# When GpSimd takes up the low halves of the weights in a filter, convolution and linear-layer kernel

## The edit

In GpSimd's program, both calls of `multiply_ramp` now stand ahead of the loop over the weight blocks, and a wait for `k_split` to reach 1 stands between them and the loop. `multiply_ramp(1)` itself is as before: it waits for `k_summed` and `wave_set` of the first group. The arithmetic and all the other engines' programs are as before.

```diff
             multiply_ramp(0)
+            multiply_ramp(1)
+            pool.wait_ge(k_split, 1)
             for n, k in enumerate((*range(W_POOL), BLOCKS)):
-                if k == 2:
-                    multiply_ramp(1)
                 pool.wait_ge(w_hi_set, k + 1)
                 lo, hi = (w_lo[:, k], w_hi[:, k]) if k < BLOCKS else (b_lo[:], b_hi[:])
                 pool.tensor_tensor(lo, w_raw[k], hi.bitcast(F32), ALU.subtract).then_inc(w_lo_set, 1)
```

## What the kernel has to compute

```python
y = irfft(rfft(x * mask, 2 * L) * rfft(filter, 2 * L))[..., :L]
y = (y + x * mask * D) * mask                  # (32, 64, 1024)
out = y @ W.T + b
scores = y @ gate_w.T + gate_b                 # 4 ranks: 8, 16, 32, 64
r = rank of the highest score                  # its weight is 1
result = x + out + (y @ A[:r].T) @ B[:, :r].T
```

## The kernel as it stood

| | before |
| --- | --- |
| time, median of 3 runs | 375.13 us (375.0 to 375.65) |
| time of one profiled execution, its span | 373.6 us |
| TensorE busy (matmuls) | 337.3 us, 90% |
| VectorE busy | 218.0 us, 58% |
| ScalarE busy | 79.3 us, 21% |
| GpSimd busy | 117.4 us, 31% |
| share of TensorE in the chain that ended last | 85% |
| share of VectorE in that chain | 12% |

### Profiler output for the unedited kernel

The page is one execution under the profiler, slowest core; times in us unless marked ns, Lnnn a source line. Parts: engine busy times, 40 slices in busy tenths (PEclk is TensorE's granted clock), DMA queues, the critical chain, the costliest instruction groups (busy, mean ns, idle before and its releaser), DMA issues.

```text
span 373.6 us, 7339 instructions
## 1 busy us (share of the span) xinstructions
PE 337.3 (90%) x2861; PEld 313.1 (84%) x2861; DVE 218.0 (58%) x544; ACT 79.3 (21%) x92; POOL 117.4 (31%) x88
## 2 busy tenths in 40 slices
PE   0033989999999999999999999999999999999996
PEld 0011889898989899998989898999989898989994
DVE  7999995576446634685657536665648543331421
ACT  2925234031222222030312222220302020201000
POOL 3749263234222514052502522160504132221300
PEclk9999999999999999999999999999999999999999
DMA  7908918473818182655629190836446371803011
GB/s 267 404 6 230 378 47 300 148 269 90 312 45 306 59 295 98 198 209 164 232 79 328 32 354 11 281 128 232 162 155 254 97 303 40 298 1 114 2 56 56
DMA packets 31625, 65.78 MB, mean 176 GB/s; under 512 B 6520, under 2 KB 7928, under 8 KB 31608
## 3 DMA queue, kind: packets, MB, share of 16 engines
q1 hardware_dynamic: 31608, 65.55, 50.0%
HBM read 56.07 MB, written 8.68 MB: 173 GB/s over the span
## 4 chain that ended last, share of the span: by engine, by line
PE 85%; DVE 12%; issue 1%; DMA 1%; DVEq 0%
PE lin L543 51%; PE conv L524 25%; PE lin L561 8%; DVE x_lo L745 1%; DVE phase L680 1%; DVE w_lo L752 1%; PE k_sum L503 1%; DVE sm_n L758 1%; DVE whole L678 1%; DVE sm_den L757 1%; DVE x_top L727 1%; DMA rate<-rates 1%; DVE ex_p L608 0%; PE z_turned L554 0%; DVE kern L719 0%
## 5 line engine op out<-in xcount | busy, mean ns | idle before, releaser
L543 PE MATMUL lin<-w_hi,y_hi 128*128 128x364 f32 x384 | 128.5, 335 | 0.0
L543 PE MATMUL lin<-w_lo,y_hi 128*128 128x364 f32 x384 | 126.4, 329 | 0.0
L543 PE MATMUL lin<-w_hi,y_lo 128*128 128x364 f32 x384 | 126.2, 329 | 0.0
L524 PE MATMUL conv<-x_hi,toep 128*128 128x256 f16 (+7 forms) x1024 | 102.0, 227 | 6.7 <-DVE x_lo L745 5.5
L524 PE MATMUL conv<-x_lo,toep 128*128 128x256 f16 (+7 forms) x512 | 95.4, 227 | 0.0
L399 POOL TENSOR_TENSOR y_lo<-y,y_hi 128x1024 fp32r<-128x1024 f32 x16 | 38.7, 2420 | 171.2 <-ACT y_hi L451 171.2
L524 PEld LDWEIGHTS conv<-x_hi,toep 128*128 128x128 f16 x1024 | 79.3, 98 | 12.0 <-DVE x_lo L745 6.4
L543 PEld LDWEIGHTS lin<-w_hi,y_hi 128*128 128x128 f32 x384 | 72.1, 188 | 0.4 <-issue 0.2
L543 PEld LDWEIGHTS lin<-w_lo,y_hi 128*128 128x128 f32 x384 | 72.3, 188 | 0.0
L543 PEld LDWEIGHTS lin<-w_hi,y_lo 128*128 128x128 f32 x384 | 72.2, 188 | 0.0
L608 DVE SCALAR_TENSOR_TENSOR y<-conv,unscale,mask 128x256 f32<-128x256 f32 x64 | 27.9, 479 | 47.9 <-PE conv L524 47.8
(11 more groups left out here) (134 smaller groups left out, 258.1 us busy)
## 6 DMA issues: line engine op xcount, KB each, us to landing
toep<-kernels SPq DMA_DIRECT2D x14, 2048.0 KB, 9.3
xc<-x_cols SPq DMA_DIRECT2D x16, 512.0 KB, 4.2
res<-x_rows SPq DMA_DIRECT2D x16, 512.0 KB, 9.3
out<-res SPq DMA_DIRECT2D x15, 512.0 KB, 2.8
toep<-kernels SPq DMA_DIRECT2D x8, 512.0 KB, 9.3
toep<-weights SPq DMA_DIRECT2D x2, 1092.0 KB, 7.1
w_late<-weights SPq DMA_DIRECT2D x2, 1092.0 KB, 10.7
swapped<-wave SPq DMA_DIRECT2D x12, 64.0 KB, 2.4
```

What stands on the lines that cost most here:

```text
L524: mm = pe.matmul(conv[h // 2][:, h % 2, d:BLOCKS], toep[:, u, part, h, d * P:(d + 1) * P], x[:, u, h, 0:n], start=(d == 0 and part == 0 an ...
L543: mm = pe.matmul(lin[c][:, 0:CH], first[:, u, k], second[:, k, c * CH:(c + 1) * CH], start=(k == 0 and first is y_hi and second is w_hi), ...
```

## Measured

Run time went up by 0.64%.

| | before | after |
| --- | --- | --- |
| first measurement, median | 375.39 us (4 runs) | 377.87 us (376.88 to 379.3, 4 runs) |
| ratio to before, 95% interval | | 1.0064 [1.0039, 1.0088] |
| measured again beside experiments, median | 375.57 us (17 runs) | 376.54 us (375.44 to 378.32, 12 runs) |
| ratio to before, 95% interval | | 1.0023 [1.0005, 1.0041] |
| profiled execution: time, its span | span 373.6 us | 379.3 us, 377.5 us |

The changed kernel is slower, by 1.0 us (0.23%) in the larger measurement. The 12 times of that measurement form two groups, and the median lies in the gap between them: six from 375.44 to 376.31 us, at a mean granted clock of 0.985 to 0.995, and six from 376.77 to 378.32 us, at 0.978 to 0.982.

A forecast was written before the change was run, and what follows sets the result against it. VectorE was taken to bound the path before about 48 us, TensorE after; wave about 43 us, then 43.2 + 0.6 + 3.2 + 0.7 + 1.0 = 48.7, 1.1 us later, gave 376.2 us, 8 times in 10 between 374.0 and 377.4.

The forecast's parts named there:

- VectorE no longer queues behind GpSimd at 12.7 us: Ahead of the kernels' split: without GpSimd's two weight halves, VectorE arrives some 4.6 us sooner, about 21.7 instead of 26.3 us.
- GpSimd then works without a break to about 42 us, and its earlier pause is gone: After the kernels' split: seven halves, some 17.3 us, plus about 3 us of VectorE's turns; VectorE loses GpSimd's 3.9 us pause.
- TensorE waits for the wave and begins slowly afterwards, so the second tile starts at 48.7 us, 1.1 later: First tile's third head: waits for the second group's wave, ending about 43 instead of 40.8 us; slow after 5 us idle.
- the sum: Second tile's start: 43.2 + 0.6 + 3.2 + 0.7 + 1.0 = 48.7 us, the 1.0 standing after the swap, heads and sum.
- a slow head: TensorE after idleness: first 128x256 matmul took 0.40 us against 0.27 after 5.54 us idle, a head about 1.5 us more.
- The other terms: From the wave to the second tile: start at 43.2 us, swap 0.6, two heads 3.2, a sum 0.7 us.
- The time is then 376.2 us, 8 times in 10 between 374.0 and 377.4: Whole kernel: second tile 1.1 us later gives 376.2 us; chances 0.27 faster, 0.25 within 0.2%, 0.48 slower.
- the first: From about 48 us on: TensorE works nearly without a break, so the second tile's convolution start, 47.65 us before, is what counts.

## Afterwards

### Why the forecast had the mechanism and missed the size

The main cause of the slowdown: the second group's wave comes later, TensorE stands idle for about 4 us in the middle of its first tile, and its clock falls to half there, so that the swap and the third head behind the pause are done at half pace. With matmuls of ones put into that pause alone, the wave as late as ever, the kernel took 374.89 us, against 376.41 us on the same chip for the change with only the `k_split` wait left out. This start-up cost 1.1 us in the execution profiled first, of 379.3 us; there a wait at 171 us and a second stretch at half clock behind it cost 2.3 us more.

- *VectorE no longer queues behind GpSimd at 12.7 us.* This held: two 128x64 operations fell from 2.48 and 2.56 us to 0.19 and 0.22 us, and the first filters were split 4.6 us sooner, at 21.7 us.
- *GpSimd then works without a break to about 42 us, and its earlier pause is gone.* This held but for the end: the low halves run from 21.8 to 40.7 us, 18.9 us in all with the delays by VectorE in them. The forecast added 3 us for those delays to 17.3 us of work, although halves of 2.5 to 2.8 us and 2.5 us for B make at least 17.5. The length cast, the mask and a weight split on VectorE, which had the earlier pause to themselves, took 7.8 us together instead of 1.9. The wave ended at 42.4 us, where 43 was forecast and 40.8 stood before. With B's low half alone held back until the wave was done, the wave ended at 40.4 us and the kernel took 375.24 us, level with the kernel before. The Trainium skill, "SBUF — State Buffer", section "Who interferes with whom", says that a VectorE operation with two inputs in SBUF, or a cast or tensor_scalar in a two-port mode, and a GpSimd operation that reads SBUF hold a shared pair of ports in turn, each for its whole length. The trace agrees: the delayed cast and mask end within 0.3 us behind GpSimd's operations, while two maximum reductions, which that page exempts, ran beside GpSimd in 2.33 us, 1.2 us each, as all 16 of the kernel do (mean 1.21 us).
- *TensorE waits for the wave and begins slowly afterwards, so the second tile starts at 48.7 us, 1.1 later.* The place held, 48.77 us in one execution and 49.07 in another, but partly by luck. The granted clock was 0.50 from 42.5 to 46.6 us, and the slow pace cost 2.1 us (swap and two heads in 5.69 us, against 3.59 with the pause filled), where the sum had 1.0, although the forecast itself put a slow head at 1.5 us more. The other terms were too long by as much: the swap began at 42.55 instead of 43.2 us, and swap, heads and sum at full pace came to 4.1 instead of 4.5 us. The Trainium skill, "TensorE: Matmul & The Clock Gate", section "What's actually happening", says that the array runs at 2.4 GHz or, after idleness, at 1.2; the two levels in the trace, 1.00 and 0.50, agree.
- *The time is then 376.2 us, 8 times in 10 between 374.0 and 377.4.* This failed. The step that missed was the first: that behind 48 us TensorE works nearly without a break, so that the second tile's start is the whole sum. No term and no width of the range was set aside for what TensorE's clock does later and in other executions. In the profiled execution a wait of 0.46 us at 171 us was followed by another stretch at half clock, 2.3 us in all, and its span was 3.9 us longer than before, not 1.1. The first four runs gave a median of 377.87 us, 0.5 us above the range; what made the other three slow isn't shown, as only this one of the four was profiled. The 12 later runs gave 376.54 us, 1.0 us above the kernel before. That this is near the forecast is luck in part: six of these times lie at 376.31 us or below, six at 376.77 or above, and none of the first four was as low as the lower six. The kernel before has executions as slow, but rarely: one of the 17 measured beside those 12, of which there is no profile, took 378.15 us where the median is 375.57.

What decided the later stretch in a given execution was not tried, and why the times of the changed kernel form two groups stays open: all its profiles are of the slower one. By an estimate from the windows, some 6 us at half clock (0.50 over 4.1 us behind the pause's end, 0.73 over the 4.3 us of the pause) take 0.008 off the mean clock of a span of 375 us, so the five faster runs at 0.995 can't have had the stretch behind the pause as long as that, if their clock was recorded whole. Why these runs still had spans some 0.3 us above those of the kernel before isn't settled either.

### What to carry to other kernels

Moving work of GpSimd out from beside VectorE gives back what it cost there, but the same work still has to run beside something of VectorE: follow it to its new neighbours and ask which of them another engine waits for. Here 4.6 us were gained ahead of the first tile, only for TensorE to wait longer inside it, and 1.6 us were lost on the wave that it waits for there. A pause of TensorE in the middle of work has a second price behind it, so compare the pace of the matmuls after it with the usual one; filling the pause shows that price by itself. And where single times form groups, look at them before the median is compared with a forecast.

### What the runs showed of the hardware

- A cast of 128x32 took 1.84 us beside GpSimd's weight halves, eleven times its 0.17 us alone, while one-element-per-partition operations in the same stretch (`x_pow`, `x_scale`) stayed at 0.15 us. Here the delay went by GpSimd's operation, not by the size of VectorE's: the subtract of 128x1092 that followed lost 2.0 us, the cast 1.7.
- A short pause can be enough to lose the clock or not: after 1.33 us of waiting for the wave (with B's low half held back) the swap ran in 0.67 us, after 3.80 to 4.36 us in 1.19 us. After a wait of 0.46 us at 171 us, and in the run with the pause filled after 0.88 us at 87 us, the small matmuls of the low-rank part followed and then a head of the convolution ran at half clock.
- At the start of a trace the granted clock can be missing from the record: in the kernel before, windows from 37.7 to 40.8 us say 1.00 while a 128x256 matmul took 0.40 us instead of 0.27. In the repeated profile of the changed kernel the same first head stands at 0.50. The duration of the matmuls is the surer sign.
